# A macaron block of two ternary feed-forward layers and a recurrent layer: new order at the beginning and at the turn, ScalarE takes part of a normalisation, TensorE multiplies constants while it waits

## The edit

At the beginning POOL builds the constants `ident16` and `off_diag` ahead of the first roots; groups 2 and 3 get roots of their own (8 columns) where they shared one instruction (16 columns); DVE takes `low_part(0)` ahead of the second scale, and has one group less of statistics ahead of the loop. PE multiplies the constants (`spin`, 18 products of 128x512) into a PSUM bank that isn't in use, in three places where it waits. In the recurrent layer POOL normalises two of the four tiles and ACT the other two for groups 2 to 15, ACT also makes `var_eps` and `neg_mean` of all groups, and POOL a `shift`. At the turn from the first layer to the recurrent one, `gates(0)` and the `turn` after it come ahead of the last `gram` and `down`. DVE takes the statistics of the third layer six steps later (steps 24 to 39 in place of 18 to 33), and the scan of a step ahead of `finish_ffn`.

```diff
         def links(l):
-            return {0: [(l, 0, 1), (l, 1, 1)] + [(l, g, 2) for g in range(2, groups, 2)],
+            return {0: [(l, g, 1) for g in range(4)] + [(l, g, 2) for g in range(4, groups, 2)],
+        def by_both(n):
+            return groups + 2 <= n < 2 * groups
@@ POOL
             def rnn_scales(g):
-                pool.wait_ge(mv_done[1], g + 1)
-                eng.tensor_scalar(var_eps[1][...], mv[1][:, cols(g), 1], 1.0, LN_EPS, ...)
-                eng.tensor_scalar(neg_mean[1][:, cols(g)], mv[1][:, cols(g), 0], -1.0, 1.0, ...)
                 pool.wait_ge(var_set[1], 2 * (g + 1))
                 eng.tensor_tensor(rstd[1][:, cols(g)], ..., ALU.pow).then_inc(rstd_done[1], 1)
+                pool.wait_ge(rstd_done[1], g + 1)
+                eng.tensor_tensor(shift[:, cols(g)], neg_mean[1][:, cols(g)], rstd[1][:, cols(g)],
+                                  ALU.mult).then_inc(shift_done, 1)
             def norm(n):
-                for t in range(TILES):
+                for t in range(POOL_TILES if by_both(n) else TILES):
+            gram_constants()
             ln_roots(0, *links(0)[0])
             norm(0)
             ln_roots(1, *links(0)[1])
-            gram_constants()
             norm(1)
             ln_roots(2, *links(0)[2])
             for s in range(0, 3 * groups):
-                if 0 <= s - 12 < groups:
-                    rnn_scales(s - 12)
+                if 0 <= s - 13 < groups:
+                    rnn_scales(s - 13)
+                if k == 0:
+                    ln_roots(3, *links(0)[3])
@@ ACT
+            def rnn_moments(g):
+                act.wait_ge(mv_done[1], g + 1)
+                if g >= 2:
+                    act.wait_ge(rstd_done[1], g - 1)
+                eng.activation(var_eps[1][...], mv[1][:, cols(g), 1], ACT.Copy, bias=LN_EPS)...
+                eng.mul(neg_mean[1][:, cols(g)], mv[1][:, cols(g), 0], -1.0)...
+            def norm_rest(n):
+                g = n - groups
+                act.wait_ge(shift_done, g + 1)
+                act.wait_ge(xt_ready, n - 1)
+                for t in range(POOL_TILES, TILES):
+                    c = g * TILES + t
+                    m = eng.activation(xn[:, n % 2, t, :], X[:, c, :], ACT.Identity, bias=shift[:, c:c + 1],
+                                       scale=rstd[1][:, c:c + 1])
+                m.then_inc(xn_act_ready, 1)
                 ffn(k, k + 1)
+                if k >= 12:
+                    rnn_moments(k - 12)
             act.preload_act_table(ACT.Sigmoid)
-            sum_squares(groups - 1)
             for r in range(groups):
                 for n in range(3):
                     gate(r, n)
                 if r + 1 < groups:
                     turned(groups + r + 1)
+                if r == 0:
+                    sum_squares(groups - 1)
+                if by_both(groups + r + 2):
+                    norm_rest(groups + r + 2)
+                if r + 4 < groups:
+                    rnn_moments(r + 4)
@@ PE
-            pe.wait_ge(consts_set, 4)
+            def spin(n):
+                for _ in range(n):
+                    pe.matmul(U[1][:, 1, :], ident16[:], off_diag[:]..., start=True, stop=True)
+            pe.wait_ge(consts_set, 6)
+            spin(9)
             pe.wait_ge(wsum_done, 2)
             pe.matmul(G[:, 0, 0:2], ones[:], abs_sum[:], ...).then_inc(wtotal_done, 1)
+            spin(6)
             pe.wait_ge(ternary_done, 1)
...
+            spin(3)
             up(0, 0)
             turn(1)
             up(0, 1)
...
-            gram(groups - 1)
-            down(groups - 1)
             for r in range(groups):
                 gates(r)
                 if r >= 1:
                     turn_back(r - 1)
                 turn(groups + r + 1)
+                if r == 0:
+                    gram(groups - 1)
+                    down(groups - 1)
@@ DVE
             mean_var(0, 0)
             weight_sum(0)
             weight_sum(1)
-            stats(0, 1)
             weight_limits()
+            ternary_below(0, ...)
             scales(0, *links(0)[0])
             ternary(0, ..., up_t)
+            stats(0, 1)
             mean_var(0, 1)
-            scales(1, *links(0)[1])
             stats(0, 2)
             mean_var(0, 2)
+            low_part(0)
+            scales(1, *links(0)[1])
+            ternary_below(1, down_raw[:])
+            ternary(1, down_raw[:], down_t)
             stats(0, 3)
             mean_var(0, 3)
-            low_part(0)
-            ternary(1, down_raw[:], down_t)
             scales(2, *links(0)[2])
-            stats(0, 4)
-            mean_var(0, 4)
             for s in range(0, 3 * groups + 2):
-                if k + 5 < groups:
-                    stats(0, k + 5)
-                    mean_var(0, k + 5)
+                if k + 4 < groups:
+                    stats(0, k + 4)
+                    mean_var(0, k + 4)
+                if 0 <= r - 1 < groups:
+                    scan(r - 1)
                 if not in_ffn:
                     finish_ffn(k, q)
-                if 0 <= r - 1 < groups:
-                    scan(r - 1)
                 if 0 <= r < groups:
                     candidate(r)
-                if 0 <= r - 2 < groups:
-                    stats(2, r - 2)
-                    mean_var(2, r - 2)
+                if 0 <= s - 24 < groups:
+                    stats(2, s - 24)
+                    mean_var(2, s - 24)
...
+                if k == 0:
+                    scales(3, *links(0)[3])
```

More of the change, by code:

```diff
@@ L19 @@
 XN_SPLIT = 4096.0
+POOL_TILES = 2
 OFF_DIAGONAL = -float(2 ** 60)
@@ L64, in build_macaron @@
         neg_mean = [sb(f"neg_mean{l}", [P, tiles]) for l in range(3)]
+        shift = sb("shift", [P, tiles])
         rstd = [sb(f"rstd{l}", [P, tiles]) for l in range(3)]
@@ L112, in build_macaron @@
         rstd_done = [sem(f"rstd_done{l}") for l in range(3)]
+        shift_done, xn_act_ready = sem("shift_done"), sem("xn_act_ready")
         xn_ready, xt_ready, xt_taken, hi_ready = sem("xn_ready"), sem("xt_ready"), sem("xt_taken"), sem("hi_ready")
@@ L265, in high_part @@
                 eng.copy(xt_hi[:, F % 2, :], T[:]).then_inc(hi_ready, 1)
+            def rnn_moments(g):
+                act.wait_ge(mv_done[1], g + 1)
+                if g >= 2:
+                    act.wait_ge(rstd_done[1], g - 1)
+                eng.activation(var_eps[1][:, g % 2, 0:TILES], mv[1][:, cols(g), 1], ACT.Copy, bias=LN_EPS).then_inc(var_set[1], 1)
+                eng.mul(neg_mean[1][:, cols(g)], mv[1][:, cols(g), 0], -1.0).then_inc(var_set[1], 1)
+            def norm_rest(n):
[7 more added lines that the diff above has]
+                m.then_inc(xn_act_ready, 1)
             def gelu(F, part):
@@ L337, in _ @@
         def _(pe):
-            pe.wait_ge(consts_set, 4)
+            def spin(n):
+                for _ in range(n):
+                    pe.matmul(U[1][:, 1, :], ident16[:], off_diag[:].rearrange("p t d -> p (t d)"), start=True, stop=True)
+            pe.wait_ge(consts_set, 6)
+            spin(9)
             pe.wait_ge(wsum_done, 2)
             pe.matmul(G[:, 0, 0:2], ones[:], abs_sum[:], start=True, stop=True).then_inc(wtotal_done, 1)
+            spin(6)
             pe.wait_ge(ternary_done, 1)
@@ L347, in turn @@
                 pe.wait_ge(xn_ready, n + 1)
+                if by_both(n):
+                    pe.wait_ge(xn_act_ready, n - groups - 1)
                 if n >= 1:
@@ L487, in weight_limits, with ternary_below @@
                 dve.wait_ge(limit_done, 1)
-            def ternary(n, raw, out):
+            def ternary_below(n, raw):
                 if n:
@@ L492, in ternary @@
                 vec.tensor_scalar(below[:], raw, limit[:, 2 * n + 1:2 * n + 2], None, ALU.is_lt).then_inc(below_done, 1)
+            def ternary(n, raw, out):
                 dve.wait_ge(below_done, n + 1)
@@ L581, in _ @@
             weight_sum(1)
-            stats(0, 1)
             weight_limits()
+            ternary_below(0, up_raw[:].rearrange("p c d -> p (c d)"))
             scales(0, *links(0)[0])
             ternary(0, up_raw[:].rearrange("p c d -> p (c d)"), up_t)
+            stats(0, 1)
             mean_var(0, 1)
-            scales(1, *links(0)[1])
             stats(0, 2)
             mean_var(0, 2)
+            low_part(0)
+            scales(1, *links(0)[1])
+            ternary_below(1, down_raw[:])
+            ternary(1, down_raw[:], down_t)
             stats(0, 3)
             mean_var(0, 3)
-            low_part(0)
-            ternary(1, down_raw[:], down_t)
             scales(2, *links(0)[2])
-            stats(0, 4)
-            mean_var(0, 4)
             for s in range(0, 3 * groups + 2):
```

## What the kernel has to compute

```python
def ternary_linear(x, w):                    # weights -1, 0, 1 by a threshold from mean(abs(w))
    alpha = jnp.mean(jnp.abs(w))
    w_t = jnp.sign(w) * (jnp.abs(w) > 0.5 * alpha)
    rms = jnp.sqrt(jnp.sum(x * x, -1, keepdims=True)) / jnp.sqrt(x.shape[-1])
    return jnp.einsum('bsd,fd->bsf', x / (rms + 1e-8), w_t)

def ffn(x):                                  # 128 -> 512 -> 128
    return ternary_linear(gelu(ternary_linear(x, w_up)), w_down)

def rnn(x):                                  # minimal gated recurrence over 256 time steps
    f, i = sigmoid(x @ Wf.T), sigmoid(x @ Wi.T)
    z = x @ Wh.T
    g = where(z >= 0, z + 0.5, sigmoid(z))   # = exp(log_g(z))
    # h[t] = f[t] * h[t-1] + i[t] * g[t], with h[-1] = 0.5
    return h

x = x + 0.5 * ffn(layernorm(x))
x = x + rnn(layernorm(x))
x = x + 0.5 * ffn(layernorm(x))
```

## Where the time went without the edit

| | us |
|---|---|
| time of the unprofiled runs, median | 316.09 |
| profiled execution, its time | 318.31 |
| its span | 316.6 |
| busy: PE | 270.1 (85%) |
| busy: DVE | 254.1 (80%) |
| busy: POOL | 229.4 (72%) |
| busy: ACT | 217.1 (69%) |
| 192 x `xn` on POOL (normalisation, L207) | 84.1, 0.452 each |
| `root` on POOL (L184), 17 of them | 47.4 |
| batch statistics on DVE (L505) | 40.9 |

### One profiled run, no edit

The page is one execution under the profiler, slowest core; times in us unless marked ns, Lnnn a source line. Parts: engine busy times, 40 slices in busy tenths (PEclk is TensorE's granted clock), DMA queues, the critical chain, the costliest instruction groups (busy, mean ns, idle before and its releaser), DMA issues.

```text
span 316.6 us, 7663 instructions
## 1 busy us (share of the span) xinstructions
PE 270.1 (85%) x2701; PEld 196.2 (62%) x2701; DVE 254.1 (80%) x795; ACT 217.1 (69%) x486; POOL 229.4 (72%) x418
## 2 busy tenths in 40 slices
PE   0366999999999998598888885967999999999983
PEld 0233887887788787254444442434878878878863
DVE  4458699999989995578999985389687887887873
ACT  1254798998998995335555452358889989989971
POOL 3897367977979774769999999694769779776131
PEclk9995999999999999959999998697999999999999
DMA  5960000000000000000000000000011111121122
GB/s 168 296 158 0 3 3 0 2 3 2 2 3 1 2 3 2 0 0 1 0 3 1 0 1 0 0 2 1 16 54 36 46 56 35 47 58 36 41 61 66
DMA packets 18037, 9.59 MB, mean 30 GB/s; under 512 B 592, under 2 KB 17872, under 8 KB 18000
## 3 DMA queue, kind: packets, MB, share of 16 engines
q1 hardware_dynamic: 16896, 8.39, 9.7%
q10 hardware_dynamic: 1104, 0.72, 0.8%
HBM read 4.92 MB, written 4.19 MB: 29 GB/s over the span
## 4 chain that ended last, share of the span: by engine, by line
PE 52%; DVE 19%; POOL 14%; ACT 7%; issue 5%; DMA 1%; POOLq 0%; DVEq 0%; ACTq 0%
PE Y L404 13%; PE U L369 8%; PE U L370 7%; PE G L391 7%; PE G L392 7%; POOL root L184 6%; DVE st L505 5%; PE T L351 4%; DVE hidden L564 4%; PE U L419 4%; POOL xn L207 3%; DVE mv L511 2%; ACT h_hi L275 2%; DVE cand L554 2%; PE G L386 2%
## 5 line engine op out<-in xcount | busy, mean ns | idle before, releaser
L207 POOL TENSOR_SCALAR xn<-X,neg_mean,rstd 128x128 f32<-128x128 f32 x192 | 84.1, 452 | 3.6 <-DVE rstd L518 0.7
L269 ACT ACTIVATE U<-U 128x1024 f32<-128x1024 f32 x64 | 65.5, 1024 | 30.9 <-PE U L370 30.6
L526 DVE SCALAR_TENSOR_TENSOR h_lo<-U,h_hi 128x1024 f16<-128x1024 f32 x64 | 77.9, 1217 | 2.0 <-ACT h_hi L275 1.9
L214 POOL TENSOR_TENSOR rms<-ssq,half 128x4 f32<-128x4 f32 x32 | 32.9, 1028 | 51.0 <-ACT square_junk L301 50.9
L275 ACT ACTIVATE h_hi<-U 128x1024 f16<-128x1024 f32 x64 | 65.9, 1030 | 1.0
L369 PE MATMUL U<-xt_hi,up_w 128*128 128x512 f16 x128 | 51.3, 400 | 12.9 <-DVE h_lo L526 7.0
L391 PE MATMUL G<-h_half,h_hi 128*128 128x128 f16 x512 | 61.1, 220 | 0.0
L392 PE MATMUL G<-h_lo,h_hi 128*128 128x128 f16 x512 | 61.0, 220 | 0.0
L404 PE MATMUL Y<-down_w,h_hi 128*128 128x128 f16 x512 | 60.6, 219 | 0.0
L404 PE MATMUL Y<-down_w,h_lo 128*128 128x128 f16 x512 | 60.6, 219 | 0.0
L392 PEld LDWEIGHTS G<-h_lo,h_hi 128*128 128x128 f16 x512 | 50.3, 98 | 3.9 <-issue 0.3
(11 more groups left out here) (69 smaller groups left out, 381.4 us busy)
## 6 DMA issues: line engine op xcount, KB each, us to landing
X<-in_L_attn_x SPq DMA_DIRECT2D x16, 256.0 KB, 5.3
out_x<-X SPq DMA_DIRECT2D x16, 256.0 KB, 2.3
up_raw<-in_L_ffn_w_up ACTq DMA_DIRECT2D x1, 256.0 KB, 4.2
down_raw<-in_L_ffn_w_down ACTq DMA_DIRECT2D x1, 256.0 KB, 5.0
gate_raw<-in_L_attn_Wh ACTq DMA_DIRECT2D x1, 64.0 KB, 4.6
gate_raw<-in_L_attn_Wi ACTq DMA_DIRECT2D x1, 64.0 KB, 4.3
gate_raw<-in_L_attn_Wf ACTq DMA_DIRECT2D x1, 64.0 KB, 4.3
```

The source lines that it names most:

```text
L207: m = eng.tensor_scalar(xn[:, n % 2, t, :], X[:, c, :], neg_mean[l][:, c:c + 1], rstd[l][:, c:c + 1], ALU.add, ALU.mult)
L269: eng.activation(U[part][:], U[part][:], ACT.Gelu, scale=1.0 / XN_SPLIT).then_inc(gelu_done, 1)
L526: vec.scalar_tensor_tensor(out=h_lo[:, F % 2, 2 * part:2 * part + 2, :], in0=U[part][:], scalar=H_SPLIT, in1=h_hi[:, F % 2, 2 * part:2 * p ...
```

## Forecast, written ahead of the run

Limits by stage: PE in the feed-forward layers, DVE with POOL close behind in the recurrent layer, mutual waits at the beginning and turn. 5 + 5 + 2.5 + 2 - 1 = 13.5 us gained gives 302.5 us, range 296 to 309.

## Timing with the edit

The kernel now needs 2.8% less time.

The changed kernel takes 307.43 us, median of 4 runs (306.66 to 307.87), against 315.94 us for the kernel before (4 runs, 315.75 to 317.27) in the same comparison. The ratio is 0.9719 with a 95% interval of 0.9685 to 0.9754. The gain is 8.5 us.

A forecast was written before the change was run, and what follows sets the result against it.

The forecast's parts named there:

- Beginning: Start of the kernel: `xt_lo` first, short roots and constants off the chain, plus about 1 us from the clock; together 5 us gained.
- Turn: First layer to recurrent layer: `gates(0)` no longer behind last `gram` and `down`, part of gate products' 2.1 us back; 5 us gained.
- Recurrent steps: Recurrent layer: about six steps lose 1.2 us of DVE work each, but PE's round leaves 0.4 us a step; 2.5 us gained.
- End of the recurrent layer: Where DVE waits for the long roots (4.53 us): shorter POOL work ahead of them gives about 2 us.
- Second feed-forward layer: Takes over about 9.5 us of statistics; DVE becomes as full as PE in the first eight steps; 1 us lost.
- ACT's new work ahead of the copy of `xt`: Recurrent steps: two normalisations and two moments a step delay the copy by over 1 us; with late statistics, about 319 us.
- late statistics that hold back the second feed-forward layer: Second feed-forward layer: held back by late statistics; with ACT's delay and little won elsewhere, about 319 us.

## Afterwards

### Why the prediction was right in most of its terms and 2.8 to 5 us too high in the sum

The main cause of the outcome is order at two places. With the old order at the turn alone put back the kernel takes 312.29 us, 4.9 us more than the changed kernel's 307.43. With the whole beginning as it was it takes 311.30 us, 3.9 us more. Added up that is 8.8 us, about the 8.5 us between the medians (4.2 and 2.7 us by the spans of the single traces). All the rest comes out near zero, because by the traces what the recurrent steps win (1.6 us) is lost again at that layer's end (1.3 us) and in the second feed-forward layer (0.8 us).

- **Beginning, predicted 5 us: right in the sum.** The two traces show 5.2 us at the fourth `xt_lo`, and with the whole beginning put back 4.3 us are lost at that mark. The prediction put most of it on the order (`xt_lo` first, the short roots, the constants out of the chain) and 1 us on the clock; with the 18 constant products alone left out 1.5 us are lost at that mark, so that some 2.8 us are the order's and not 4: both shares were mis-sized, in opposite ways. The products bring the higher level at 8.2 us where it came at 28.4 us without them, but the chain of the first 21 us runs through DMA, statistics and POOL's roots, which TensorE's clock does not shorten. By the medians the products are worth only 0.6 us (308.04 without them), less than the runs are spread: 1.1 us came back when the clock fell for a shorter time at the end of the recurrent layer.
- **Turn, predicted 5 us: right, and a little small.** The traces show 6.4 us. With the old order put back 4.3 of them go again; with the new one the first gates start 1.4 us behind the start of the last `h_lo` and no longer 5.6. The other 2.0 are the clock's: the six gate products of the next group took 4.95 us in the profiled execution of the kernel before, between 134.4 and 141.2 us at the lower level, and 2.84 in the changed kernel. With the old order put back they took 2.84 too, because the low stretch there was shorter and ended before them (127.8 to 131.2 us). So the prediction was right that part of this goes with PE being kept busy: both traces with the old order have a low stretch at the turn, behind waits of PE of 2.38 and 1.95 us, and none of the six with the new order has one (the wait is 0.43 us in the changed kernel). How long the clock stays low is another matter. Whether the 4.95 us are the kernel's or one execution's is not shown, as there is one trace of each kernel.
- **Recurrent steps, predicted 2.5 us: the mechanism was right, the size was 0.9 too large.** The step went from 4.70 to 4.39 us, for five steps and not for six at 0.4, since DVE has two sets of statistics a step again from group 8 on (4.7 us). Three limits stood at nearly the same height in the kernel before: DVE with 4.70 us, POOL with 4.65 and PE's round with 4.4. With the statistics put back to their old steps DVE bounds it again at 4.70 us (309.32 us in all); with the normalisation put back on POOL alone POOL does, but only behind group 6, since it works ahead (308.61 us).
- **End of the recurrent layer, predicted 2 us gained: this step failed, it lost 1.3 us.** The prediction saw that DVE waits there for the third layer's root (4.53 us) and reasoned that shorter POOL work ahead of it would bring that root forward. It overlooked what the diff moved into its way: `rnn_scales` runs one step later (s - 13 in place of s - 12), so the last group's recurrent root of 1.01 us and its shift of 0.20 now stand in POOL's queue right ahead of the root that DVE waits for. DVE waits 5.06 us, and the scan behind it starts 0.5 us later after `cand` 12 than before. The other 0.8 us are the clock's: both kernels have a low stretch of 6.9 us here, but in the changed one it starts 1.2 us behind that scan and no longer 2.1, so that more of PE's transpositions fall into it. With the third layer's root alone moved ahead of `rnn_scales` the kernel takes 305.64 us, 1.8 us less: the wait is 3.80 us, and the clock between 182 and 189 us is 0.76 in place of 0.52. Even then the end of the layer takes 22.8 us against 23.8 before, so shorter POOL work is worth about 1 us here and not 2. Nor does that root alone set the wait: with the normalisation all on POOL and `rnn_scales` back at its old step it is 5.04 us. The Trainium skill ("TensorE: Matmul & The Clock Gate", section "HAM oscillation — how this bites in real kernels") tells of a kernel in which the wait between two bursts puts TensorE back to its lower level each time; the idle times of PE just ahead of the low stretch, 3.51 us in the changed kernel and 2.98 before, agree with it.
- **Second feed-forward layer, predicted 1 us lost: right.** It takes 0.8 us longer (88.09 against 87.32 us from first to last `xt_lo`), and the late statistics of DVE are the cause: with them alone moved back it takes 87.34 us. A short low stretch in the first steps of this layer costs another 0.8 us, but in the kernel before as well.

The sum was 13.5 us. The term with the wrong sign, 3.3 us off, and 0.9 us of the steps are what lies between it and the 10.7 us of the profiled executions, less what the turn gave more. The other 2 us down to the measured 8.5 are the profiled execution from which the rows were read: it took 318.31 us where the median was 316.09. By the mean clocks it spends more time at the lower level than a run of the faster group does; in which stage is not shown, since no run of that group has a trace. The range of 296 to 309 us held the time, near its upper end.

The prediction named two dangers. The first, ACT's new work ahead of the copy of `xt`, did not come: the copy follows the transpositions without a gap in the changed kernel's chain (135.66 us, copy at 135.69), with ACT busy 7.36 of 10 us between 160 and 170. The second, late statistics that hold back the second feed-forward layer, came, with no more than the 0.8 us above.

### What to carry to other kernels

When a diff moves an instruction by one step in an in-order queue, look at the steps where rare work (here one root in two steps) shares the queue, and not only at the usual one: 1.2 us ahead of the wrong instruction cost 1.8 us in all, more than the relieved engines won in five steps (1.6). Before an engine is relieved, write down the round of each of the others: with three limits between 4.4 and 4.7 us, taking 1.2 us off one gives 0.3. And take the terms of a sum from a profiled execution that lies at the median, or ask of each long row at a low clock whether other traces have the low stretch at the same place.

### What the runs showed of the hardware

- Most runs of the kernel before come in two groups 2.3 us apart (in the last comparison 315.78 to 316.02 and 318.19 to 318.37 us) with mean granted clocks of 0.971 and 0.960; two others lie between them (317.27 us, and 317.47 at 0.966). As an estimate from these clocks, the slower group spends some 7 us more at the lower level (4.0% against 2.9% of the clock lost, at half speed, of spans of 316.5 and 314.1 us: 25.3 against 18.2 us). The Trainium skill ("TensorE: Matmul & The Clock Gate", section "What's actually happening") says that what sets the clock runs on freely and does not start anew with a kernel, so that the point of the change differs from run to run of the same one. The two groups agree with it; that this is their cause is not shown.
- Early in the changed kernel, while DVE worked on the ternary weights, four `xn` of POOL took 2.31 us; the four of the next group take 1.75:

```profile
14.32 2.31 POOL L212 TENSOR_SCALAR xn<-X,neg_mean,rstd 128x128 f32<-128x128 f32 x4 [0.32 <-DVE rstd L562]
...
19.68 1.75 POOL L212 TENSOR_SCALAR xn<-X,neg_mean,rstd 128x128 f32<-128x128 f32 x4 [0.32 <-DVE rstd L562]
```

  The Trainium skill ("GPSIMD Engine Reference", section "1. Specifications") has VectorE and GpSimd share their interfaces to SBUF, with contention where a VectorE instruction reads two inputs from SBUF, as the one that makes `down_t` from `down_raw` and `below` at 14.62 us does; the two rows agree, but no run here took DVE's work away to show that this is the cause.
